# A graph network's second layer in one order of beats, and all scatters of its row table in the first dense stage

## The diff under test

Layer 1 becomes one list of beats that VectorE, ScalarE, TensorE and SyncE all walk through: "d" is a dense pair; "e", "s" and "f" are the three steps of an edge chunk (statistics; rows and turns; product), a chunk every 1.5 pairs; "n" is a batch norm; "b" is a chunk of the second product and "c" one of the sums, both now with dense pairs between them. By `layer1_beats` 77 of the 102 beats "d" (98 pairs and four to drain) stand in the edge part, 10 among the "b", 15 among the "c". GpSimd walks its chunks without beats. All 49 map chunks are scattered in the first dense stage. The edge's fields are fetched as three integers straight into a table kept for the whole layer, without copies; the dst rows get a third buffer, in the space of the mask; ScalarE issues their spill instead of SyncE; 1b and 1c use other banks and buffers than the dense pairs.

```diff
+def run_beats(beats, stages, counts):
+
+    done = dict.fromkeys(counts, 0)
+    for kind in beats:
+        n = done[kind]
+        done[kind] += 1
+        for lag, stage in stages.get(kind, ()):
+            if 0 <= n - lag < counts[kind]:
+                stage(n - lag)
...
+def spread_beats(first, second):
+
+    beats, taken = [], 0
+    for i, kind in enumerate(first):
+        beats.append(kind)
+        while taken < len(second) and (taken + 1) * len(first) <= (i + 1) * len(second):
+            beats.append(second[taken])
+            taken += 1
+    return beats
...
-        EARLY_MAP = 34
+        EARLY_MAP = 49
...
+        def layer1_beats():
+
+            due = {}
+            for c in range(CHUNKS + 1):
+                at = 2 + (3 * c + min(c, CHUNKS - EARLY_MAP)) // 2
+                if c < CHUNKS:
+                    due.setdefault(at, []).append("e")
+                    due.setdefault(at + 1, []).append("s")
+                due.setdefault(at + 2, []).append("f")
+            beats, last = [], max(due)
+            for n in range(last + 1):
+                beats += sorted(due.get(n, []), key="fse".index) + ["d"] * (n < last)
+            left = PAIRS + 4 - last
+            second = left * 2 // 5
+            beats += ["n"] + spread_beats(["b"] * (CHUNKS + 2), ["d"] * second) + ["n"]
+            return beats + spread_beats(["c"] * (CHUNKS + 3), ["d"] * (left - second))
+
+        LAYER1 = layer1_beats()
+        COUNTS = {"d": PAIRS, "e": CHUNKS, "s": CHUNKS, "f": CHUNKS, "n": 2, "b": CHUNKS, "c": CHUNKS}
+
...
-            run_steps(PAIRS, [(0, loads), (5, store_x3), (5, store_out)] + slow, CHUNKS)
...
+            loads(0)
+            loads(1)
+            return {"d": [(-2, loads), (4, store_x3), (4, store_out)]}
...
-        l1_src_in, l1_dst_in, l1_spilt = sems("l1_src_in", 2), sems("l1_dst_in", 2), sems("l1_spilt", 2)
-        ends_s, ends_d = rows_o[:, 0:2], rows_o[:, 2:4]
+            return {"d": [(1, lambda t: product(2 * t)), (0, lambda t: turn(2 * t)), (1, lambda t: product(2 * t + 1)),
+                          (0, lambda t: turn(2 * t + 1))]}
+
+
+
+        l1_src_in, l1_dst_in, l1_spilt = sems("l1_src_in", 2), sems("l1_dst_in", 3), sems("l1_spilt", 3)
+        ends_s = [rows_o[:, 0], rows_o[:, 1]]
+        ends_d = [rows_o[:, 2], rows_o[:, 3],
+                  mask[:, :, :].rearrange("p a f -> p (a f)").bitcast(F32)[:, 0:G * XW].rearrange("p (g d) -> p g d", g=G)]
         TURNED_S, TURNED_D, PRODUCT = 5, 6, 4
...
-            def tables(c):
-                pool.wait_ge(pay_in[c % 4], 64 * (c // 4) + 64)
-                nc.gpsimd.tensor_copy(slice_of(src_t, c, G), pay[:, c % 4, :, 0])
-                nc.gpsimd.tensor_copy(slice_of(weight_t, c, G), pay[:, c % 4, :, 2])
-                nc.gpsimd.tensor_copy(slice_of(dst_t, c, G), pay[:, c % 4, :, 1]).then_inc(tables_ready, 1)
-                pool.wait_ge(tables_ready, c + 1)
...
-            def late_map(c):
...
+            fields(0)
+            for c in range(CHUNKS):
+                if c + 1 < CHUNKS:
+                    fields(c + 1)
+                pool.wait_ge(pay_in[c % 2], 64 * (c // 2) + 64)
+                gather_src(c)
+                gather_dst(c)
                 if EARLY_MAP + c < CHUNKS:
                     map_ends(pool, nmax, EARLY_MAP + c)
-
-            return [(0, 0, fields), (0, 1, tables), (0, 1, gather_src), (1, 1, gather_dst), (1, 1, late_map)]
...
-            return [(0, 1, stats), (0, 1, chain), (1, 1, scale), (0, 4, lambda c: bn_stats_of(v, c, l1_hidden))]
+            return {"e": [(0, stats), (0, chain)], "s": [(0, scale)], "f": [(1, lambda c: bn_stats_of(v, c, l1_hidden))]}
...
+            def spill(c):
+                wait(a, ne.scaled, c + 1)
+                a.dma_start(dst_rows[c].rearrange("p (g d) -> p g d", g=G), ends_d[c % 3][:, :, 0:P]).then_inc(l1_spilt[c % 3], 16)
+
...
-            run_steps(CHUNKS, [(0, act), (1, keep)])
+            return {"b": [(0, act), (1, keep)]}
...
-            run_steps(CHUNKS, [(0, lambda c: bn_stats_of(v, c, l1b_hidden))])
+            return {"b": [(2, lambda c: bn_stats_of(v, c, l1b_hidden))]}
...
+            def rows_in(c):
+                if c == 0:
+                    wait(sp, l1_rows_s, CHUNKS)
+                    wait(sp, l1_rows_d, CHUNKS)
+                    wait(sp, l1_degs, CHUNKS)
+                    for s in range(3):
+                        sp.wait_ge(l1_spilt[s], 16 * len(range(s, CHUNKS, 3)))
+                if c >= 4:
+                    l1c_spilt.wait(sp, c - 4)
+                sp.dma_start(rows_o[:, c % 4, :, 0:P], dst_rows[c].rearrange("p (g d) -> p g d", g=G)).then_inc(l1c_rows[c % 4], 16)
...
+            run_beats(LAYER1, {**dense2_sync(sp), **layer1c_sync(sp)}, COUNTS)
+            for s in range(4):
+                sp.wait_ge(dense_out[s], 48 * len(range(s, BLOCKS, 4)))
+            l1c_spilt.wait_all(sp)
+            sp.sem_inc(ends2_stored, 1)
+            phase_end(sp, "layer1")
...
-            dense2_pool(pool, layer1a_pool(pool, nmax, emax))
+            layer1a_pool(pool, nmax, emax)
...
+            def norms(i):
+                if i == 0:
+                    batch_norm_vector(v, 0, E1G, E1BE)
+                    v.tensor_scalar(coef_t[:, :], deg_t[:, 0, :], 1.0, None, ALU.max).then_inc(index_chain, 1)
+                    v.wait_ge(index_chain, 1)
+                    v.scalar_tensor_tensor(coef_t[:, :], deg_t[:, 1, :], 1.0, coef_t[:, :], ALU.max, ALU.mult).then_inc(coef_made, 1)
+                else:
+                    batch_norm_vector(v, 1, E2G, E2BE)
+                    v.wait_ge(coef_rooted, 1)
+                    v.reciprocal(coef_t[:, :], coef_t[:, :]).then_inc(index_chain, 1)
+                    v.wait_ge(index_chain, 2)
+                    for s in range(2):
+                        v.wait_ge(pay_in[s], 64 * len(range(s, CHUNKS, 2)))
+                    v.tensor_tensor(coef_t[:, :], coef_t[:, :], weight_t, ALU.mult)
+
+            run_beats(LAYER1, {**dense2_vector(v), **layer1a_vector(v), "n": [(0, norms)], **layer1b_vector(v),
+                               **layer1c_vector(v)}, COUNTS)
+            phase_end(v, "layer1")
```

More of the change, by code:

```diff
@@ L62, in build_gnn @@
     before_line = dram("before_line", (2, 2 * P))
-    payload = dram("payload", (E, 4))
+    payload = dram("payload", (E, 3), I32)
     e_rows = dram("e_rows", (P * TILES, P))
@@ L304, in build_gnn @@
         (l2_norm,) = in_turn("l2_norm", CHUNKS)
[L305 to L308, removed]
+        (l1_copied, l1b_act, l1c_act) = in_turn("l1_copied_and_later", CHUNKS, CHUNKS, CHUNKS)
+        (l1_copied_d, scanned1) = in_turn("l1_copied_d_and_later", CHUNKS, CHUNKS)
+        (l1_mm, l1b_mm, l1c_turned) = in_turn("l1_mm_and_later", CHUNKS, CHUNKS, CHUNKS)
+        (l1_hidden, l1b_hidden, l1c_ready) = in_turn("l1_hidden_and_later", CHUNKS, CHUNKS, CHUNKS)
         (d2_root, l2_root) = in_turn("d2_root_and_later", PAIRS, CHUNKS)
@@ L501, in index_of, with field_of @@
             return bass.IndirectOffsetOnAxis(ap=table[:, at:at + 1], axis=0)
+        def field_of(field, t, g):
+            at = t * G + g
+            return bass.IndirectOffsetOnAxis(ap=pay[:, at, field:field + 1], axis=0)
         def scan(v, t, op, mask_ring, bank, dest, scanned, read_by):
@@ L641, in build_gnn, with dense2_sync @@
         scrap = [square, rows4(banks[7][:, :])]
-        def dense2_sync(sp, slow):
+        def dense2_sync(sp):
             def loads(t):
@@ L725, in final_x, with dense2_scalar @@
                 v.tensor_tensor(final[0:n, b % 2, :], x3_slots[b % 4][0:n], quiet[0:n, :], ALU.add).then_inc(d2_ready.sem, 1)
[L727 to L736, removed]
+            return {"d": [(0, stats), (3, clamp), (0, lambda t: nd.spread(v, t)),
+                          (3, invert), (2, lambda t: leak(2 * t)), (0, lambda t: nd.between(v, t)), (0, lambda t: centre(2 * t)),
+                          (0, lambda t: nd.variance(v, t)), (2, lambda t: leak(2 * t + 1)), (0, lambda t: centre(2 * t + 1)),
+                          (3, lambda t: new_x(2 * t)), (3, lambda t: new_x(2 * t + 1)),
+                          (3, lambda t: final_x(2 * t)), (3, lambda t: final_x(2 * t + 1))]}
+        def dense2_scalar(a):
             def copy(b):
@@ L765, in length, with dense2_tensor @@
                 nc.scalar.activation(len_small[:, t % 4, 1], len_small[:, t % 4, 0], ACT.Sqrt).then_inc(d2_root.sem, 1)
[L767 to L771, removed]
+            return {"d": [(1, lambda t: copy(2 * t)), (2, lambda t: squares(2 * t)), (1, lambda t: copy(2 * t + 1)),
+                          (1, lambda t: nd.root(a, t)), (1, lambda t: fifth(2 * t)), (2, lambda t: squares(2 * t + 1)),
+                          (1, lambda t: fifth(2 * t + 1)), (2, length)]}
+        def dense2_tensor(p):
             def turn(b):
@@ L856, in stats @@
             def stats(c):
-                s = c % 2
+                s, d = c % 2, c % 3
```

(58 more changed lines are left out.)

106 lines of the change are left out of this document (32 added, 74 removed).

## The computation

```python
h = jnp.maximum(_layernorm(x, axis=-1), 0.0)
x = x + _L0_gnn_ref(h, src, dst, W, b)      # scatter of edge messages at its end
h = jnp.maximum(_layernorm(x, axis=-1), 0.0)
x = x + _L1_gnn_ref(h, edge_index, ...)
# layer 1, per edge, then summed by dst
    edge_features = jnp.concatenate([x[src], x[dst]], axis=1)
    h = edge_features @ W1.T + b1
    h = jax.nn.relu(_batchnorm(h, g1, be1))   # mean and variance over all edges
    h = h @ W2.T + b2
    edge_updates = jax.nn.relu(_batchnorm(h, g2, be2))
    x_out = jax.ops.segment_sum(edge_updates, dst, num_segments=x.shape[0])
# layer 2, dense part, per node (the nodes with edges are redone in its edge part)
    h_N = h_N + ego_embedding @ W1
    h = jnp.where(h_N >= 0, h_N, 0.2 * h_N)
    h = h / jnp.maximum(norm(h), 1e-12)
```

## The kernel as it stood

| what | value |
|---|---|
| time, median of 3 | 3302.62 us (3300.91 to 3305.55) |
| the profiled execution | 3298.23 us, span 3296.4 us |
| GpSimd busy in the span | 2377.8 us (72%) |
| VectorE busy | 2217.2 us (67%) |
| ScalarE busy | 1773.6 us (54%) |
| TensorE busy | 1765.4 us (54%) |
| DMA, mean over the span | 150 GB/s |
| mean granted TensorE clock | 0.752 |

### One profiled run, no edit

How to read it: one execution, slowest core, us unless ns; L and a number is a source line. 1 busy time by engine, 2 the same in 40 slices (tenths; PEclk the granted TensorE clock), 3 DMA queues, 4 the chain that set the end, 5 groups by cost and what they waited for, 6 DMA issues and landing times.

```text
span 3296.4 us, 39840 instructions
## 1 busy us (share of the span) xinstructions
PE 1765.4 (54%) x8759; PEld 1312.2 (40%) x8759; DVE 2217.2 (67%) x8157; ACT 1773.6 (54%) x5706; POOL 2377.8 (72%) x2314
## 2 busy tenths in 40 slices
PE   0101999994333255556666666664066663554453
PEld 0101766663333244444554544323055553332231
DVE  6631888884333378889999999768088886433332
ACT  0001999994333256667777777773077775322221
POOL 4776777778888777777777777777755553777777
PEclk9999999996555567777777777785578887655556
DMA  6334999975554376666666666338144453322222
GB/s 226 97 86 159 299 305 290 256 210 57 54 55 49 65 189 165 177 186 220 208 212 221 201 209 220 108 105 283 39 108 118 121 124 83 92 82 85 86 86 65
DMA packets 379389, 494.51 MB, mean 150 GB/s; under 512 B 72071, under 2 KB 200637, under 8 KB 379154
## 3 DMA queue, kind: packets, MB, share of 16 engines
q1 hardware_dynamic: 288210, 389.28, 37.7%
q0 software_dynamic: 90944, 102.70, 16.4%
HBM read 247.13 MB, written 246.22 MB: 150 GB/s over the span
## 4 chain that ended last, share of the span: by engine, by line
POOL 30%; DVE 20%; issue 17%; ACT 13%; DMA 10%; PE 6%; SPq 3%; ACTq 0%; DVEq 0%; POOLq 0%
ACT na_h L277 7%; POOL src_row_t L561 7%; POOL rows_ab L1067 7%; POOL out_x L1226 6%; POOL state L632 5%; DMA state<-rows_ab,end_t 4%; DVE nd_stat L238 4%; DVE xin L715 4%; DMA out_x<-feat_cd 3%; DVE ne_stat L238 3%; POOL feat_b L524 2%; POOL feat_cd L524 2%; DVE feat_cd L725 2%; ACT feat_a L452 2%; ACT feat_cd L452 1%
## 5 line engine op out<-in xcount | busy, mean ns | idle before, releaser
L1067 POOL DMA_INDIRECT rows_ab<-state,src_row_t x392 | 393.6, 1004 | 270.1 <-ACT na_h L277 119.5
L787 PE MATMUL bank<-m1w,feat_a 128*128 128x128 f32 x1568 | 292.1, 347 | 211.2 <-DVE feat_b L696 140.1
L787 PEld LDWEIGHTS bank<-m1w,feat_a 128*128 128x128 f32 x1568 | 277.1, 260 | 273.5 <-issue 242.3
L632 POOL DMA_INDIRECT state<-rows_ab,end_t x196 | 304.4, 1553 | 59.8 <-issue 47.9
L238 DVE BATCH_NORM_STATS2 ne_stat<-rows_ab 128x6 f32<-128x128 f32 x392 | 85.2, 280 | 370.3 <-DMA rows_ab<-state,src_row_t 369.8
L827 POOL DMA_INDIRECT rows_o<-state,src_t x196 | 207.0, 1056 | 100.2 <-issue 90.7
L837 POOL DMA_INDIRECT rows_o<-state,dst_t x196 | 231.1, 1179 | 59.7 <-issue 59.4
L561 POOL DMA_INDIRECT src_row_t<-row_of,src_t x196 | 219.4, 1119 | 65.0 <-issue 65.0
L261 ACT ACTIVATE ne_small<-ne_small,eps_col 128x4 f32<-128x4 f32 (+1 forms) x147 | 43.4, 295 | 388.9 <-DVE ne_small L256 388.9
L277 ACT ACTIVATE na_h<-xin,nd_small 128x128 f32<-128x128 f32 x528 | 249.3, 744 | 0.5 <-DVE nd_small L270 0.5
L810 POOL DMA_INDIRECT pay<-payload,idx_dst x196 | 202.1, 1031 | 61.5 <-issue 59.5
(11 more groups left out here) (226 smaller groups left out, 6602.8 us busy)
## 6 DMA issues: line engine op xcount, KB each, us to landing
state<-rows_o SPq DMA_DIRECT2D x244, 260.0 KB, 4.0
state<-xin SPq DMA_DIRECT2D x195, 256.0 KB
out_x<-feat_cd SPq DMA_DIRECT2D x195, 256.0 KB
rows_ab<-state SPq DMA_DIRECT2D x131, 260.0 KB, 4.5
xin<-in_x SPq DMA_DIRECT2D x131, 256.0 KB, 4.8
mask<-mask_line SPq DMA_DIRECT2D x196, 128.0 KB, 3.3
xin<-state SPq DMA_DIRECT2D x98, 256.0 KB, 2.7
xin<-state SPq DMA_DIRECT2D x64, 260.0 KB
```

Source lines behind the costliest of these rows:

```text
L632: pool.indirect_dma_start(out=state, out_offset=index_of(end_t[:, 0, :], c, g), in_=messages[c % 4][:, g, :], in_offset=None, compute_op=A ...
L787: last = nc.tensor.matmul(banks[2 + b % 2][0:n, g * P:(g + 1) * P], feat_a[:, b % 2, g * P:g * P + n], W["m1w"][:, :], start=True, stop=True)
L1067: pool.indirect_dma_start(out=rows_ab[:, s, g, 0:width], out_offset=None, in_=source, in_offset=index_of(src_row_t[:, :], c, g), bounds_ch ...
```

## Measured

The kernel now needs 3.5% more time.

| | median, us | lowest to highest | ratio to before, 95% interval |
|---|---|---|---|
| before | 3301.87 (4 runs) | 3300.91 to 3305.55 | |
| changed | 3419.64 (4 runs) | 3413.46 to 3422.84 | 1.0352 [1.0334, 1.0370] |

The changed kernel is 118 us slower. Its profiled execution has a span of 3417.2 us, 120.8 more than before.

The account below looks back on a forecast made before the run. GpSimd bounds the gathers: layer 1 starts at 1181, gathers end at 2014, then some 130, about 205 and 20 us lead near 2370. Layer 2 starts where it did, near 2372; predicted 3300 us, range 3250 to 3335.

Parts of the forecast that it names:

- The gather part: Layer 1 edge chunks: GpSimd bounds them at about 16.5 us each, 49 chunks, 808 us, some 25 of tail, to 2014.
- the sums with their pairs: Last part of layer 1: VectorE limits it, about 205 us, with 20 us of barriers and bubbles, ending near 2370.
- The front: First dense stage: 60 more GpSimd operations cost 77 us, 74 on the path; layer 1 starts at 1181 instead of 1107.
- Behind the gathers: About 22 dense pairs left, 178 us of VectorE, beside second product (some 130 us, ScalarE limiting) and sums (about 205, VectorE).
- The lookups: Row lookups, 285 us behind the gathers, end by 2280 and are hidden; before they ended at 2370, holding layer 2 back.
- The strongest way to the other side: Dense work fills VectorE without bubbles through layer 1, roughly 1,060 us from 1181; layer 2 starts near 2290, kernel about 3225.

## Afterwards

### Why the prediction was wrong

The forecast was no clear change, 3300 us; it was 3420. Part of its frame was right: 15 more map chunks at the front delay the layer, GpSimd and not VectorE paces the gathers at 1.5 dense pairs a chunk, and the dense pairs left over are paid behind the first batch norm. Two terms of its sum failed. The gather part was put at 833 us and took 905.5, and the sums with their pairs were put at 205 us, with 20 for all barriers, and took 261.5. Two waits that the rewrite brought had no term at all.

The main cause of the measured outcome comes in two parts. **68 of the 118 us are the order of the work.** GpSimd's map scatters at the front start layer 1 73 us later, and layer 1, in which VectorE has 1055 us of work before and after, does not lose idle time for it: VectorE waits for GpSimd during the gathers (556.6 us busy of 660, where it was 648.0), and the pairs that are left over lengthen the two parts behind. With both new waits removed the changed order takes 3369.5 us against 3301.7 for the old order with the same buffers. Neither half of the new order does this alone: early maps with two pairs a chunk take 3311.3 us (+10), maps where they were and 1.5 pairs for all but the first 15 chunks 3324.2 (+23), both 3369.5 (+68). **The other 50 us are two waits that the rewrite brought.** SyncE waits for the landing of a store (3.4 us) that it has only just issued before it loads rows and mask of the next chunk of the sums, and VectorE takes its statistics in the same beat as ScalarE makes their input. With the first removed the changed kernel takes 3390.3 us, with both 3369.5. In the old order of the work the same two waits cost 120.6 us (3422.3 against 3301.7); the denser order hides more than half of them, which is why the spacing looks useful (3386.9 against 3422.3, maps where they were) as long as they are there and harmful (3324.2 against 3301.7) once they are gone.

Point by point:

- The front. Said: 74 us, layer 1 from 1181. Measured: the first field fetch at 1182.9, 73.2 us later. Right. (The slack was put at 3 us; the scatters of layer 0 moved by 72.7 us for 77 of new work, so it was 4.)
- The gather part. Said: GpSimd limits it with 16.5 us a chunk, 808 us and 25 of tail, first batch norm at 2014. Measured: GpSimd limits it, but with 863 us from first fetch to last gather, 17.6 a chunk, and the batch norm at 2088.4. Right in mechanism, mis-sized by 55 us and by 18 in the tail, the largest miss of the sum. Twelve transfers at the undisturbed 1.0 us and 0.30 make 15.6 us a chunk, 764 in all; the transfers that took longer add 95 us, which makes 859 of the 863. The prediction took its means from 1500 to 2000 us of the kernel before. There the transfers met VectorE's additions about as often (59 of 320, against 52 of 338 after) but were longer than 1.0 us by only 26 us in sum, against 59 after. The old rate was also not 19.3 us a chunk: once the late maps were through, the field fetches came 18.7 us apart. So the new spacing saves 1 us a chunk and not 2.8, while each chunk leaves half a dense pair, some 4 us of VectorE, for later: with both waits removed and the maps early, 1.5 pairs a chunk instead of two shortened the gather part by 50 us, and lengthened the second product by 67 and the sums by 51.
- Behind the gathers. Said: 130 us for the second product with its pairs, 205 for the sums with theirs, 20 of barriers. Measured: 136.9 and 261.5. The first is nearly right; the second failed. It was priced by VectorE's busy time, which came out near (196 us), although the diff moved a wait for a landed store from VectorE into SyncE's queue. With no dense pair at all the sums took 228 us, 4.63 a chunk, where before their last store was issued after 118; with the store issued a beat earlier and the masks ahead the changed kernel needs 234 with its pairs.
- What is left without the waits. With both removed the gather part still takes 890 us instead of 833, the second product 137 instead of 130 and the sums 237 instead of 205 and the 20. The mis-sized gather part is most of that, so the prediction would have missed by some 70 us even without the waits.
- The lookups. Said: hidden, ending by 2280. They end at 2335.5, the gathers before them being longer, and are hidden.
- The strongest way to the other side was that VectorE fills up and layer 2 starts near 2290. VectorE's work in the layer is 1055 us, as said there; its idle time did not go to near 50 but to 248 us. The least seen in any kernel was 144, with all pairs among the gathers, the maps early and both waits removed, and that kernel still took 3311 us: there GpSimd's lookups ran until 2381.5 and held back layer 2, which began at 2383.6.

The Trainium skill, "SBUF — State Buffer", section "Who interferes with whom", says that a VectorE instruction with two SBUF inputs contends with a GpSimd instruction that reads SBUF. The trace agrees: an indirect transfer, whose row numbers lie in SBUF, took 2.74 instead of 1.00 us beside two additions of that kind, and writing them as scalar_tensor_tensor, with the same two inputs, changed nothing (3416.6 against 3419.6 us). The same section infers that such an addition leaves the making of descriptors alone, since that needs the write side. The measured durations show that an indirect transfer as a whole is not left alone; which part of it stands still they do not show. Nor is such a delay a cost everywhere: the old order with both waits removed has 99 us of it in its gathers, against 52 in the kernel before, and takes 3301.7 us; GpSimd has slack there in all but the first 313 us of layer 1.

### What to carry to other kernels

When work is moved ahead of a stage, ask which engine the stage is bound by and whether its idle time falls by as much as its start is delayed; busy time of the bounding engine between two markers tells it in one row. When a step is thinned out, price what another engine still needs for it: here half a dense pair less a chunk freed some 4 us of VectorE and shortened the chunk by about 1, and the rest came back later. When the wait for a free buffer moves to a queue that also carries the loads, count how much lies between the issue of the store and the wait for it: with next to nothing there each step of the sums here lasted as long as a landing and three issues. And do not tune an order of work on top of such waits: it is then tuned to hide them.

### What the runs showed of the hardware

An indirect transfer of GpSimd that reads rows or fields takes 0.99 to 1.00 us by the median in every kernel here; the scatters of layer 0 into `state` take 1.55. The gathers of the changed kernel take up to 2.74 us when they meet two VectorE additions of 128x512 floats from SBUF that together last 1.29 us. That transfer began 0.58 us before the additions and ended 0.87 us after them. Of the transfers of that kernel whose additions began before them or at most 0.6 us after them, all but three of 72 were lengthened, and these ended 0.86 to 0.88 us after the additions, wherever they had begun; the 16 whose additions began 0.8 us or more after them took 1.0 us. Why the end follows at that distance is not shown. A transfer that began at 1512.32 beside eight scalar_tensor_tensor of 128x128 with two SBUF inputs, some 0.34 us each, took 1.10 us:

```profile
1512.21 2.18 DVE L758 SCALAR_TENSOR_TENSOR xin<-feat_b,len_small,rows_ab 128x128 f32<-128x128 f32 x8
```

The long transfer at 1513.73 began under the same eight, so they may have a share in its length.
